# Two of four query pairs split in the second stage, two between the maxima of the third; residual sums on another engine

**Profiler page.** The page is one execution under the profiler, slowest core; times in us unless marked ns, Lnnn a source line. Parts: engine busy times, 40 slices in busy tenths (PEclk is TensorE's granted clock), DMA queues, the critical chain, the costliest instruction groups (busy, mean ns, idle before and its releaser), DMA issues. The chain is left out here.

```text
span 439.3 us, 6401 instructions
## 1 busy us (share of the span) xinstructions
PE 313.1 (71%) x2220; PEld 203.1 (46%) x2220; DVE 265.5 (60%) x578; ACT 135.3 (31%) x278; POOL 128.0 (29%) x173
## 2 busy tenths in 40 slices
PE   1655759838469650560899888798489998978884
PEld 0434435415358430210565545356377776756343
DVE  3886544488897739570578866759236642457054
ACT  1323224455402210010566555220045442424010
POOL 1954223430300024010111210077760004720472
PEclk9958755979959985555699999699689998999699
DMA  7300799479997002896234300593899984995333
GB/s 250 110 0 2 129 126 137 57 265 343 343 342 239 0 0 37 179 143 74 95 106 127 119 7 2 222 414 117 297 402 339 357 297 122 332 359 178 106 108 96
DMA packets 59733, 76.62 MB, mean 174 GB/s; under 512 B 5243, under 2 KB 55163, under 8 KB 57875
## 3 DMA queue, kind: packets, MB, share of 16 engines
q1 hardware_dynamic: 44227, 54.32, 42.2%
q10 hardware_dynamic: 12080, 12.42, 11.8%
q0 software_dynamic: 3392, 9.44, 6.3%
HBM read 41.37 MB, written 34.70 MB: 173 GB/s over the span
## 5 line engine op out<-in xcount | busy, mean ns | idle before, releaser
L1360 DVE TENSOR_REDUCE c_nm<-pm 128x2 f32<-128x512 f32 x64 | 41.0, 684 | 28.5 <-PE pm L1428 27.8
L1325 ACT ACTIVATE c_pT<-c_pe 128x1024 f32<-128x1024 f32 x32 | 32.8, 1024 | 38.8 <-PE c_pe L1447 38.8
L1678 POOL DMA_INDIRECT expert_rows_in<-XN,d_slots x32 | 31.9, 998 | 15.8 <-issue 15.8
L1447 PE MATMUL c_pe<-c_QS,KS 99*128 99x256 bf16 x128 | 20.8, 288 | 15.8 <-DMA c_QS<-max_parts 15.8
L1428 PE MATMUL pm<-KS,c_QS 96*128 96x256 bf16 x128 | 26.9, 321 | 6.4 <-DMA c_QS<-q_parts 3.6
L1966 PE MATMUL pm<-ident,d_xg 128*128 128x128 f32 x144 | 22.4, 305 | 9.2 <-DMA d_xg<-expert_rows_in 9.2
L1115 PE MATMUL po<-WGU,ident 128*128 128x256 f32 x72 | 19.5, 431 | 9.3 <-DVE WGU L1044 8.0
L1286 POOL TENSOR_TENSOR c_nmr<-c_nmT,c_nms 16x128 f32<-16x128 f32 x8 | 3.3, 418 | 73.0 <-ACT c_nmT L1315 73.0
L1855 DVE TENSOR_TENSOR d_sgs<-d_pgu,d_sgs 128x256 f32<-128x256 f32 x18 | 7.6, 424 | 27.7 <-ACT d_sgs L1733 27.6
L1974 PE MATMUL d_pgu<-d_WGU,d_xgT 128*64 128x128 f32 x384 | 23.9, 277 | 0.2 <-issue 0.2
L1966 PEld LDWEIGHTS pm<-ident,d_xg 128*128 128x128 f32 x144 | 17.5, 154 | 13.0 <-DMA d_xg<-expert_rows_in 10.3
(11 more groups left out here) (288 smaller groups left out, 696.5 us busy)
## 6 DMA issues: line engine op xcount, KB each, us to landing
expert_rows_in<-b_zeros SPq DMA_DIRECT2D x6, 2048.0 KB, 16.4
d_xg<-expert_rows_in SPq DMA_DIRECT2D x18, 512.0 KB, 7.6
expert_rows_out<-d_hs ACTq DMA_DIRECT2D x16, 512.0 KB, 7.3
d_WGU<-w_gu_dram SPq DMA_DIRECT2D x3, 2048.0 KB, 10.9
expert_rows_out<-b_zeros SPq DMA_DIRECT2D x2, 2048.0 KB, 18.0
KS<-k_parts SPq DMA_DIRECT2D x6, 512.0 KB
d_WD<-w_down_turned_dram SPq DMA_DIRECT2D x3, 1024.0 KB, 13.4
c_QS<-q_parts ACTq DMA_DIRECT2D x6, 384.0 KB, 13.2
```

The source lines that it names most:

```text
L1325: nc.scalar.activation(pT[:, b % 2, u // 2, 4 * (u % 2):4 * (u % 2) + 4, :], PE2[u % 2][:, :].rearrange("p (h q) -> p h q", h=4), ACT.Exp, ...
L1360: nc.vector.tensor_reduce(nm[:, b % 2, h, :], PM[h % 2][:, :].rearrange("p (c l) -> p c l", c=NC), X_AXIS, ALU.max, negate=True).then_inc( ...
L1447: last = nc.tensor.matmul(PE2[u % 2][:, k * T:(k + 1) * T], KS[0:ROWS + 3, b, h0 + k, c * P:(c + 1) * P], QS[0:ROWS + 3, b, h0 + k, :], st ...
L1678: pool.indirect_dma_start(out=XG[hh][:, :], out_offset=bass.IndirectOffsetOnAxis(ap=slots[:, hh, i:i + 1], axis=0), in_=XN[:, HB * hh + i ...
```

**Timings so far.**

- median of 3 runs: 442.26 us (440.83 to 443.26)
- the profiled execution: 441.03 us, span 439.3 us
- TensorE matmuls busy: 313.1 us (71%)
- VectorE busy: 265.5 us (60%)
- ScalarE busy: 135.3 us (31%)
- GpSimd busy: 128.0 us (29%)

**Task.**

```python
x = x + _L0_xattn_ref(_layernorm(x), ctx, ...)      # first stage
x = x + _L0_ffn_ref(_layernorm(x), ...)             # second stage
x = x + _L1_xattn_ref(_layernorm(x), ctx, ctx, gamma)  # third stage
x = x + _L1_ffn_ref(_layernorm(x), ...)             # fourth stage: experts

def _L1_xattn_ref(q, k, v, gamma):                  # B 8, 8 heads of 16, 256 queries and keys
    qk = jnp.einsum('bhdq,bhdl->bhql', qh, kh) * scale
    sm = jax.nn.softmax(qk, axis=-1)
    ret = jnp.einsum('bhql,bhdl->bhdq', sm, vh)
    return gamma * ret.reshape(B, Dv, Lq)
```

**Modification.** The queries are split in four pairs of items. Pairs 0 and 1 are normalised (ScalarE), and their rests formed (TensorE subtracts the parts from the value with a negated identity, ScalarE rounds), in the second stage, as soon as their rows' moments are in; pair 0 is also stored and loaded there. Pairs 2 and 3 are split in the third stage and are stored and loaded by the queue that also carries the maxima. The values' transposes move from the third stage into the second. The residual sum of the second stage is a VectorE addition instead of an identity matmul and a copy. In the first stage the first pair is normalised before the statistics of items 2 to 7 are taken. Memory is reassigned so that all this fits.

```diff
         nc.scalar.activation(f.G[:, l, :], qg[:, P:P + T], ACT.Silu)
         nc.scalar.copy(f.D[:, l, :], qg[:, 384:400]).then_inc(f.s_qgd, 1)
         nc.scalar.copy(f.KV[:, l, :], kv[:, 0:384]).then_inc(f.s_kv, 1)
+
+
+class Queries:
+
+    GROUPS = ((0, 2), (2, 4), (4, 6), (6, 8))
+
+    def __init__(q, sb, sem, route):
+        q.mv = sb("c_mv", [P, NB, 2])
+        q.vare = sb("c_vare", [P, NB])
+        q.rstd = sb("c_rstd", [P, NB])
+        q.shift = sb("c_shift", [P, NB])
+        q.minus = route.mask[:, 0:2, :].rearrange("p b e -> p (b e)")
+        q.s_shift, q.s_act, q.s_pe = sem("c_shift"), sem("c_parts"), sem("c_rests")
+        q.s_qd, q.s_qin = sem("c_q_stored"), sem("c_q_loaded")
+
+    def moments(q, nc, link, stats, lo, hi):
+        for b in range(lo, hi):
+            last = nc.vector.bn_aggr(q.mv[:, b, :], stats[:, b, :])
+        link(last)
+        return nc.vector.tensor_scalar(q.vare[:, lo:hi], q.mv[:, lo:hi, 1], EPS, None, ALU.add)
+
+    def shifts(q, nc, lo, hi):
+        return nc.vector.scalar_tensor_tensor(q.shift[:, lo:hi], q.mv[:, lo:hi, 0], -1.0, q.rstd[:, lo:hi], ALU.mult, ALU.mult)
+
+    def normed(q, nc, X, xn, g):
+        lo, hi = q.GROUPS[g]
+        for b in range(lo, hi):
+            nc.scalar.activation(q.parts[g][:, 0, b - lo, :], X[:, b, :], ACT.Identity, bias=q.shift[:, b:b + 1], scale=q.rstd[:, b:b + 1])
+        for b in range(lo, hi):
+            last = nc.scalar.activation(xn[:, b, :], X[:, b, :], ACT.Identity, bias=q.shift[:, b:b + 1], scale=q.rstd[:, b:b + 1])
+        return last
+
+    def next_part(q, nc, bank, g, j):
+        lo, hi = q.GROUPS[g]
+        return nc.scalar.copy(q.parts[g][:, j, :, :], bank.rearrange("p (b t) -> p b t", t=T))
+
+    def rest(q, nc, bank, xn, ident, g, n):
+        lo, hi = q.GROUPS[g]
+        for b in range(lo, hi, 2):
+            half = bank[:, (b - lo) * T:(b - lo + 2) * T]
+            nc.tensor.matmul(half, ident[:, :], xn[:, b:b + 2, :].rearrange("p b t -> p (b t)"), start=True, stop=False)
+            for j in range(n):
+                last = nc.tensor.matmul(half, q.minus[:, :], q.parts[g][:, j, b - lo:b - lo + 2, :].rearrange("p b t -> p (b t)"), start=False, stop=(j == n - 1))
+        return last
+
+    def store(q, eng, g):
+        eng.wait_ge(q.s_act, (3, 6, 10, 12)[g])
+        eng.dma_start(q.qd[g], q.parts[g]).then_inc(q.s_qd, 16)
+
+    def load(q, eng, g, rows):
+        if rows[0] == 0:
+            eng.wait_ge(q.s_qd, 16 * (g + 1))
+            if g:
+                eng.wait_ge(q.s_qin, 16 * 6 * g)
+        for j in rows:
+            eng.dma_start(q.QS[g][16 * j:16 * (j + 1), :, :, :].rearrange("d h b t -> d h (b t)"),
+                          q.qd[g][:, QPART[j], :, :].rearrange("(h d) b t -> d h (b t)", h=8)).then_inc(q.s_qin, 16)
+
+    def rows(q, n, b, h):
+        return q.QS[b // 2][0:n, h, b % 2, :]
 
 
 def stage_a(nc, shared, x, ctx_in, theta_wT, phi_wT, g_wT, out_wT2, col_consts, gamma2, beta2, conv_cols, w_qg, w_kv, rw, rot, w_out,
...
                 ins.then_inc(s_dv, 1)
                 dve.wait_ge(s_dv, n[0])
 
-            for j, (lo, hi) in enumerate(((0, 2), (2, NB))):
-                dve.wait_ge(sx[j], 16)
-                for b in range(lo, hi):
-                    last = nc.vector.bn_stats(stats[:, b, :], X[:, b, :])
-                link(last)
-                for b in range(lo, hi):
-                    last = nc.vector.bn_aggr(mv[:, b, :], stats[:, b, :])
-                link(last)
-                nc.vector.tensor_scalar(vare[:, lo:hi], mv[:, lo:hi, 1], EPS, None, ALU.add).then_inc(s_mv, 1)
-
             def xnorm(i):
                 s = i % 2
                 dve.wait_ge(s_rstd, 1 if i == 0 else 2)
...
                     b = 2 * i + j
                     last = nc.vector.tensor_scalar(xn[:, s, j, :], X[:, b, :], mv[:, b, 0:1], rstd[:, b:b + 1], ALU.subtract, ALU.mult)
                 last.then_inc(s_xn, 1)
+
+            for j, (lo, hi) in enumerate(((0, 2), (2, NB))):
+                if j:
+                    xnorm(0)
+                dve.wait_ge(sx[j], 16)
+                for b in range(lo, hi):
+                    last = nc.vector.bn_stats(stats[:, b, :], X[:, b, :])
+                link(last)
+                for b in range(lo, hi):
+                    last = nc.vector.bn_aggr(mv[:, b, :], stats[:, b, :])
+                link(last)
+                nc.vector.tensor_scalar(vare[:, lo:hi], mv[:, lo:hi, 1], EPS, None, ALU.add).then_inc(s_mv, 1)
 
             def take_g(i):
                 dve.wait_ge(s_g, i + 1)
...
             per = N_TILES // 6
             for j, rows in [(j, shared.XG[i]) for i in range(2) for j in range(3)] + [(2, shared.YD[0]), (2, shared.YD[1])]:
                 sp.dma_start(rows[P * per * j:P * per * (j + 1), :].rearrange("(p t) d -> p t d", p=P), shared.zeros[:, :].unsqueeze(1).broadcast_to([P, per, T])).then_inc(shared.s_zeroed, 16)
+            queries.store(sp, 0)
+            queries.load(sp, 0, range(6))
 
         @block.gpsimd
         def _(pool):
...
                 link(pool.tensor_tensor(t5[:, :, :, 1, :], k5[:, :, :, 0, :], sin, ALU.mult))
                 pool.tensor_tensor(KR[:, ls, :], r1k[:, :, :], r2k[:, :, :], ALU.add).then_inc(s_kr, 1)
                 pool.wait_ge(s_kr, g + 1)
+            for g, (lo, hi) in enumerate(((0, 2), (2, 4), (4, 8))):
+                pool.wait_ge(shared.s_mv, 7 + g)
+                pool.tensor_tensor(queries.rstd[:, lo:hi], queries.vare[:, lo:hi], half[:, 0:hi - lo], ALU.pow).then_inc(shared.s_rstd, 1)
 
         @block.scalar
         def _(act):
...
                 act.wait_ge(s_p, l + 1)
                 front.take_projections(nc, PQG[l % 2], PKV[l % 2], l)
 
-            def take_sums(i):
-                l = (0, 1, 2, 3, 6, 7, 4, 5)[i]
-                act.wait_ge(s_y2, i + 1)
-                nc.scalar.copy(X[:, l, :], PJ[i % 2][:, 0:T]).then_inc(s_x2, 1)
+            def first_query_part(g):
+                act.wait_ge(queries.s_shift, g + 1)
+                queries.normed(nc, X, on, g).then_inc(queries.s_act, 1)
+
+            def next_query_part(g, j):
+                act.wait_ge(queries.s_pe, 2 * g + j)
+                queries.next_part(nc, rests[g], g, j).then_inc(queries.s_act, 1)
 
             normed(2)
             normed(3)
...
             silu(3)
             for l in range(4, L):
                 take_projections(l)
+            for i in range(NG):
+                act.wait_ge(s_vt, i + 1)
+                nc.scalar.copy(VO[:, 2 * i:2 * i + 2, :, :, 0:16].rearrange("p b c h n -> p (b c h) n"), PX[i % 2][:, :].rearrange("p (x n) -> p x n", n=16)).then_inc(s_vz, 1)
             weight_of_choice(1)
             for g, (lo, hi) in enumerate(NORMED):
                 act.wait_ge(s_O, (4, 6, 8)[g])
                 nc.scalar.activation(sq[:, lo:hi, :], sums(lo, hi - lo).rearrange("p (l t) -> p l t", t=T), ACT.Square).then_inc(s_sq, 1)
                 act.wait_ge(s_ve, g + 1)
                 nc.scalar.activation(std[:, lo:hi, :], ve[:, lo:hi, :], ACT.Sqrt).then_inc(s_std, 1)
+                if g == 1:
+                    next_query_part(0, 1)
                 for j, l in enumerate(range(lo, hi)):
                     i = (0, 4, 6)[g] + j
                     act.wait_ge(s_ot, i + 1)
                     if i >= 2:
                         act.wait_ge(s_y2, i - 1)
                     nc.scalar.copy(oT[:, i % 2, 0:T], PX[i % 2][:, 0:T]).then_inc(s_ots, 1)
-                    if i % 2:
-                        take_sums(i - 1)
-                        take_sums(i)
+                if g == 1:
+                    next_query_part(0, 2)
+                if g == 2:
+                    next_query_part(1, 1)
+                    next_query_part(1, 2)
+                if g < 2:
+                    first_query_part(g)
 
         @block.vector
         def _(dve):
...
                                              ind[:, 0:hi, :].unsqueeze(1).broadcast_to([P, 4, hi, H]), ALU.is_equal))
                 link(nc.vector.tensor_tensor(AC[:, ls, 0:hi, :], same[:, ls, 0:hi, :], cf[:, ls, :].unsqueeze(2).broadcast_to([P, 4, hi, H]), ALU.mult))
 
-            def attend(i):
+            def choice_weights(i):
 
                 l = ORDER[i]
                 m = l + 1
-                at = L * T * ((i - 4) % 2) if i >= 4 else 4 * T * i
                 if i in (0, 4):
                     dve.wait_ge(s_kr, 1 + i // 4)
                 link(nc.vector.tensor_tensor(prod[:, 0:m * P].rearrange("p (m x) -> p m x", m=m),
                                              QR[:, l, :].unsqueeze(1).broadcast_to([P, m, P]), KR[:, 0:m, :], ALU.mult))
                 link(nc.vector.reduce_sum(S[:, 0:m * H], prod[:, 0:m * P].rearrange("p (x d) -> p x d", d=DK), X_AXIS))
                 link(nc.vector.tensor_tensor(S2[:, 0:m * H], S[:, 0:m * H], AC[:, l, 0:m, :].rearrange("p m h -> p (m h)"), ALU.mult))
+
+            def products(i):
+
+                l = ORDER[i]
+                m = l + 1
```

(181 more changed lines are left out.)

66 lines of the change are left out of this document (32 added, 34 removed).

**Effect.** New time over old: 0.9318, so faster.

The kernel after takes 411.74 us (median of 4 runs, 410.98 to 412.18) against 441.58 us before; the ratio is 0.9318, with a 95% interval of 0.9284 to 0.9351. It is 29.8 us faster, about 4 us more than the 26 us that the prediction summed.

The account below looks back on a forecast made before the run. The prediction took serial waits at the second-to-third-stage handover as the bound. From 441.58 us it took 31 to 34 us gained, 3 to 8 given back and about 1 for the first stage: net 26, so 416 us, range 408 to 426.

Parts of the forecast that it names:

- 31 to 34 us gained: Third stage's first exponent scores: predicted to start at about 175 or 178 us, 31 to 34 us earlier than 208.6.
- 1 for the first stage: First stage: its earlier normalisation was predicted to give about 1 us.
- this chain: Second-to-third-stage handover: serial way from last moments to first scores, about 23 us, TensorE doing only value transposes.
- The first maxima waited behind the big load: Third stage: first maxima's trip, 16.8 us against 3.3; the 13.5 us difference read as waiting behind six items' queries.
- The start of the third stage: End of second stage: VectorE additions and new moments were to start the third stage 2 to 3 us later, near 163.5.
- the eight VectorE sums: Second stage: residual additions on VectorE, 3.4 us by estimate, partly in idle time, partly repaid by dropped identity matmuls.
- From the third stage's start to the first exponent scores: Early third stage: 5.5 us of maxima, 2.3 us to the store and 3.3 us for the trip.
- pair 1's load in the way: Early third stage: this load could put the first exponent scores at 178 us instead of about 175.
- The give-back: Third stage: pairs 2 and 3 load on the maxima's queue, charged 3 to 8 us over two or three items.
- three items each held for 13.5 us: Third stage, strongest way to slower: three items' maxima wait behind loads, about 450 us; slower by over 0.5% had chance 0.03.

**Why the prediction was right.**

The prediction said 416 us in a range of 408 to 426; the kernel took 411.74 us, 29.8 us (6.8%) less than before. Direction and mechanism held; the terms of the sum were off in both directions. With its terms as stated, 31 to 34 us gained, 3 to 8 given back and 1 for the first stage, the sum gives 24 to 32 us; it took 26. That the measured time is so near is in part luck: the third stage started some 8 us earlier than forecast, and the way from there to the first exponent scores was 2 to 5 us longer.

**Main cause: the way from the second stage's last statistics to the first scores, 23.5 us before and 2.2 us after.** Normalising, splitting, storing and loading the first queries stood one behind another at the third stage's start; now the first pair is in place when that stage begins. With the split left in the second stage and only this pair's store and load put back into the third, the first scores came 11 us later and the kernel took 420.84 us: the early store and load carry 9.1 us. The rest of the way, normalising and splitting, is read from the two traces; no run put it back by itself. The part of the prediction that read this chain from the trace and took it away whole was right.

**The first maxima waited behind the big load: right, but the wait was worth nothing by itself.** The prediction put the 13.5 us that the first item's trip took beyond the second's down to the load of the other six items' queries. With that load held back in the kernel before until the first maxima were through, the trip took 3.2 us, and TensorE then stood 21.2 us for the same load at the next item's scores; the kernel took 449.38 us, 7.8 us more. So holding the load back does not pay while it is one load; in the kernel after, with the load cut into pairs of which two come later, the first store of the maxima's parts landed in 2.6 us (issued at 163.08 us, the next issue at 165.68). Here the Trainium skill, page "DMA: Bandwidth & Descriptors", section "Issuing engines are not separate DMA queues", says that transfers started by different engines run on the same 16 DMA engines and interleave. The trace agrees: the load came from ScalarE's queue, the maxima's store from SyncE's, and the store landed in 14.2 us with the load in flight and in 1.4 us in the kernel that held the load back.

**The start of the third stage: the step that failed.** The prediction added the eight VectorE sums (0.42 us each measured, 0.43 forecast) and the moments, and had the third stage start 2 to 3 us later. It started 5.2 us earlier (first work on VectorE at 155.27 us for 160.43). Two things were left out of the sum. First, two changes of order: normalising the first pair ahead of the other statistics, and turning and convolving the last pair early in the second stage. Done alone in the kernel before, they cut a wait of VectorE for ScalarE from 2.98 to 1.15 us, started the third stage 4.1 us earlier and gave 438.07 us, 3.5 us less; the prediction had 1 us for the first and nothing for the second. Second, a sum on VectorE also removes a matmul, a copy on ScalarE and their hand-overs: with the old way put back into the kernel after, the third stage began 4.6 us later, some 3.8 of them from the sums, though the end came out at 413.03 us, too near to 411.74 to be told apart. An operation was counted where it was added, and what it replaced on the path only "partly". The two together are worth about 8 us at the third stage's start; since it is only 5.2 us earlier, all that was added to the second stage (the query work, the moments and the values' transposes) costs about 3 us, an estimate by that difference that takes the gains to add up.

**From the third stage's start to the first exponent scores: sized too small.** The sum had 5.5 us of maxima, 2.3 us to the store of their parts and 3.3 us from the store to the scores, some 11.5 us from the stage's start, or 14.5 with pair 1's load in the way; it was 16.2 us (155.27 to 171.48). By the trace pair 1's load did not make it long: TensorE had no idle time before these scores. Between the maxima and them it worked on item 1's scores and formed rests of pairs 2 and 3 (each normalised value less its first parts), the rests taking about 6 us by the starts of the rows (161.05 to 163.18, 165.00 to 167.56 and 170.41 to 171.48). The prediction charged these two pairs for their loads and not for their splitting. That this work, and not the trip behind it, set the time is read from the trace; no run took it out.

**The give-back: sized rightly, its cause only in part.** The prediction charged 3 to 8 us for the pairs that are loaded between the maxima. From the second store of maxima to the last, the third stage took 55.5 us against 48.2, 7.3 us more. The stores of items 1 to 3 landed in 2.5, 4.3 and 3.7 us, against 1.4, 1.4 and 1.6 before. It is not the pairs' loads alone: with the fourth stage's weights moved two items later, items 2 and 3 landed in 1.5 and 1.4 us and the maxima were through 5.1 us sooner; with a further pair's load put ahead of the weights of items 3 and 4, the landings of items 4 and 5 grew from 1.4 and 1.6 to 5.4 and 5.9 us and the kernel took 423.87 us. Nor is it the weights alone: item 1's store, behind a whole pair's load with no weights beside it, took 2.5 us, and 3.1 us in the run with the later weights. So both hold it up. How close ahead of the store they are issued seems to count too: weights of 1 MB issued 4.0 us ahead of item 2's store left it at 1.4 us in the kernel before; in the kernel after they went out 1.9 us ahead of it, behind half a pair's load, and it took 4.3. No run takes these two apart. Not isolated: the load of the maxima's parts now takes 0.71 us to issue, against 0.25 us.

The way in which the prediction could have been on the other side, three items each held for 13.5 us, did not come: no landing went over 4.3 us.

**What to carry to other kernels.**

When a stage opens with a chain of split, store and load, prepare only the first piece in the stage before, down to the load, and let the others follow between the work; a small first load that leaves one big load behind it only moves the wait. When a small transfer is on the path of every step, look at what is issued just ahead of it: here weights issued 4.0 us ahead of a store cost it nothing (1.4 us), a pair's load ahead of it cost 1 to 2 us of landing, and the two together 2 to 4. And when an operation moves to another engine, price what it replaces with the hand-overs, not only the operation.

**What the runs showed of the hardware that was not expected.**

A 12 KB store took from 1.4 to 14.2 us to land, by what else the DMA engines had to carry, and being in another engine's queue did not protect it: the 14.2 us were measured with the load in ScalarE's queue and the store in SyncE's.

TensorE's granted clock was low where its work had holes: its mean was 0.50, the lower level of 1.2 GHz, over the kernel before's first scores and the hole behind them (183.5 to 208.6 us), 0.69 over the first stretch of the third stage after (155 to 171.5 us), and 0.98, nearly all at 2.4 GHz, over its later part (205 to 241 us). A short wait does not settle it: in the kernel after four exponent matmuls took 1.03 us at 180.24 us, behind a wait of 2.38 us, but four score matmuls took 0.60 us at 155.32 us behind a wait of 1.84 us; in the kernel before a wait of 0.95 us was followed by 1.03 us (215.94 us).

With the new layout of the maxima's parts the issue of one 12 KB load on SyncE took 0.71 us in place of 0.25, although it moves the same bytes in fewer, longer runs. Every kernel here with the new layout shows it and none with the old one; no run changed the layout alone.
